# The first cross-attention's query preparation, taken in half tiles, with the next tile's first square and sum put ahead of a tile's logarithm and scaling

## The chip, the core and the metric

The kernel runs on one core of one Trainium2 chip. The metric is the device time of one execution in microseconds (us), as the median of three runs of the kernel before. Below, TensorE is PE, VectorE is DVE, ScalarE is ACT and GpSimd is POOL.

## The reference, cut to what matters

The program is a small Perceiver: six residual blocks over x of shape (64, 32, 128), that is 2048 tokens of 128 features. The change touches only the first block, a cross-attention of the tokens to a context of 257 keys, and in it only what is done once, before the loop over the context:

```python
def _l2norm(x):
    n = jnp.sqrt(jnp.sum(jnp.square(x), axis=-1, keepdims=True))
    return x / jnp.maximum(n, 1e-12)
...
Qn = _layernorm(Q, ln1_g, ln1_b)          # Q is already a layer norm of x
q = _split_heads(Qn @ wq, B, Nq)          # 16 heads of 64
qn = _l2norm(q)                           # every head of every token on its own
attn = jnp.einsum('bhqk,...', qn, kn)     # no softmax follows
...
```

So for each token there is one 128 by 1024 projection, sixteen sums of 64 squares, sixteen inverse roots, and a scaling of the 1024 results.

## The kernel before, in words

All features lie on partitions and tokens along the free dimension, in one array of 2048 tokens. `q_phase` (L2113) is the first of the program's blocks of code with its own order per engine. No planner is involved: each engine has a list of instructions written out in Python, and semaphores order the engines against each other. It is followed by a barrier, and then by `context_loop`, which needs everything that `q_phase` has made.

`q_phase` first does the double layer norm in four parts of 512 tokens. Then it goes through 16 tiles of 128 tokens. For tile t:

- PE, `queries(t)`: two products of 128x512 into the two banks of `q_ps[t % 2]` (L2197), after `q_scaled` says that tile t-2 has been scaled out of it.
- ACT, `square(t)`: two squares of 128x512, one for each bank, into `sq` (L2325).
- DVE, `norm(t)`: two sums over heads into `rq` (L2431), and a maximum against a floor on all 16 sums (L2435), here called the guard.
- ACT, `rsqrt(t)`: logarithm (L2330) and exponential (L2332) of the 16 sums: the inverse roots.
- DVE, `scale(t)`: one multiplication of 128x1024 out of PSUM into `qs` (L2440).
- PE, `turn(t)`: eight 128x128 transposes of `qs` into the only `t_ps` (L2212), after `qn_kept` says that tile t-1 has been copied out of it.
- ACT, `keep(t)`: the copy of `t_ps` into `qn` (L2336).

The orders in the loop are: PE `queries(t+2)`, `turn(t)`; ACT `square(t)`, `rsqrt(t)`, `keep(t-2)`; DVE `norm(t)`, `scale(t)`. Between the tiles lie other pieces, each at a fixed t. On ACT, after `rsqrt` and `keep`, these are exponentials of 128x512 of the layer norm (t = 2, 3, 5, 7, 10, 11), a copy `keep_wvo(1)` (t = 2), and the steps for the 257th key of the context (t = 3, 6, 8, 9, 13) and the high half of `wk` (t = 14). On DVE, after `scale`, they are two layer-norm steps of 128x512 (t = 3, 5), one such step (t = 6, 8, 11, 12), statistics and the affine step for the last key (t = 2, 4), its sum of squares (t = 9) and its scaling (t = 10), and the low half of `wk` (t = 15). On PE, after `turn`, they are `wvo_half(1)` (t = 0), small transposes (t = 4, 11), `last_keys` (t = 6, L2223), `last_values` (t = 13, L2240) and `own_scores(0)` (t = 14). After the loop come four groups of scores and outputs for the last key.

Ahead of the loop, PE does `queries(0)`, `queries(1)` and `wvo_half(0)`. `keep_wvo(0)` (L2341) on ACT stands after `rsqrt(1)`; PE's `wvo_half(1)` (L2204), which stands in the queue ahead of `queries(3)`, waits for it.

Of the kernel before, what the change touches and what calls it, by code (L numbers as in the profile page):

```python
# [10 lines left out]
BANK = 512  # L11
# [4 lines left out]
ACT = mybir.ActivationFunctionType  # L16
ALU = mybir.AluOpType
AX_X = mybir.AxisListType.X
# [33 lines left out]
def wait_past(eng, sem, value):  # L52

    if isinstance(value, int) and value <= 0:
        return
    eng.wait_ge(sem, value)
# [22 lines left out]
def bcast(ap, n):  # L79

    return ap.unsqueeze(2).broadcast_to([ap.shape[0], ap.shape[1], n])
# [2002 lines left out]
XH = 16  # L2084
XDH = 64
XC = XH * XDH // P
# [26 lines left out]
def q_phase(nc, sem, x_in, consts, dram, entry, w, vec, q_res, qn, wvo, wk_hi, wk_lo, craw, c_loaded):  # L2113


    with ExitStack() as inner:
        def sbi(name, shape, dt=F32):
            return inner.enter_context(nc.sbuf_tensor("x_" + name, shape, dt))
# [4 lines left out]
        q_ps, t_ps, m_ps = banks[0:2], banks[2], banks[3]  # L2123
# [4 lines left out]
        sq = sbi("sq", [P, 2, HALF])  # L2128
        qs = sbi("qs", [P, 2, HALF])
        rq = sbi("rq", [P, 2, XH])  # L2130
# [24 lines left out]
        tiles = TOK // P  # L2155
# [9 lines left out]
        with nc.Block() as block:  # L2165
# [18 lines left out]
            def _(pe):  # L2184
# [7 lines left out]

                def queries(t):
                    pe.wait_ge(xq_ready, 1 + t // per)
                    wait_past(pe, q_scaled, t - 1)
                    for j in range(2):
                        nc.tensor.matmul(q_ps[t % 2][:, j * BANK:(j + 1) * BANK], xq[:, t * P:(t + 1) * P],  # L2197
                                         w0[:, X_WQ + j * BANK:X_WQ + (j + 1) * BANK], start=True, stop=True).then_inc(q_ready, 1)

# [6 lines left out]
                    last.then_inc(wvo_ready, 1)  # L2206

                def turn(t):
                    pe.wait_ge(q_scaled, t + 1)
                    wait_past(pe, qn_kept, t)  # L2210
                    for c in range(XC):
                        last = nc.tensor.transpose(t_ps[:, c * P:(c + 1) * P], qs[:, t % 2, c * P:(c + 1) * P], ident[:, :])  # L2212
                    last.then_inc(q_turned, 1)

# [82 lines left out]
            def _(act):  # L2297
# [8 lines left out]
                def log_twice(p):  # L2306
                    act.wait_ge(ln_var, p + 1)
                    nc.scalar.activation(tmp[:, of(p)], ln_bank(p), ACT.Ln, scale=1.0 + 1e-5, bias=eps10).then_inc(ln_log, 1)
# [4 lines left out]
                def exp_twice(p):  # L2313
                    act.wait_ge(ln_log, (1, 2, 5, 6)[p])
                    nc.scalar.activation(tmp[:, of(p)], tmp[:, of(p)], ACT.Exp, scale=-0.5).then_inc(r12_done, 1)

                def exp_once(p):
                    act.wait_ge(ln_log, LOGS)
                    nc.scalar.activation(r1[:, of(p)], r1[:, of(p)], ACT.Exp, scale=-0.5).then_inc(r1_done, 1)

                def square(t):
                    for j in range(2):
                        act.wait_ge(q_ready, 2 * t + j + 1)
                        wait_past(act, ss_ready, 2 * (t - 2) + j + 1)
                        nc.scalar.activation(sq[:, t % 2, j * BANK:(j + 1) * BANK], q_ps[t % 2][:, j * BANK:(j + 1) * BANK],  # L2325
                                             ACT.Square).then_inc(q_squared, 1)

                def rsqrt(t):
                    act.wait_ge(ss_kept, t + 1)
                    nc.scalar.activation(rq[:, t % 2, :], rq[:, t % 2, :], ACT.Ln, scale=NORM_SCALE).then_inc(ss_log, 1)  # L2330
                    act.wait_ge(ss_log, t + 1)
                    nc.scalar.activation(rq[:, t % 2, :], rq[:, t % 2, :], ACT.Exp, scale=-0.5, bias=back8).then_inc(rq_done, 1)  # L2332

                def keep(t):
                    act.wait_ge(q_turned, t + 1)
                    nc.scalar.activation(qn[:, :, t * P:(t + 1) * P], t_ps[:, :].rearrange("p (c t) -> p c t", t=P),  # L2336
                                         ACT.Copy).then_inc(qn_kept, 1)
# [13 lines left out]
                log_once(0)  # L2351
                log_once(1)
                log_twice(2)
                square(0)
                log_twice(3)
                log_once(2)
                log_once(3)
                rsqrt(0)
                square(1)
                rsqrt(1)  # L2360
                keep_wvo(0)
                for t in range(2, tiles):
                    square(t)
                    rsqrt(t)
                    keep(t - 2)
                    if t == 2:
                        exp_twice(2)
                        keep_wvo(1)
                    if t == 3:
                        act.wait_ge(l_mv, 1)  # L2370
                        nc.scalar.activation(lrstd[:, :], lmv[:, 1:2], ACT.Ln, bias=eps5[0:B]).then_inc(l_log, 1)
                        act.wait_ge(l_log, 1)
                        nc.scalar.activation(lrstd[:, :], lrstd[:, :], ACT.Exp, scale=-0.5).then_inc(l_rstd, 1)
                        exp_twice(3)
                    if t == 5:
                        exp_once(0)
                    if t == 6:
                        act.wait_ge(l_turned, 1)
                        act.wait_ge(l_cleared, 2)
                        nc.scalar.activation(kn_last[:, :], m_ps[:, 0:B], ACT.Copy).then_inc(l_cols, 1)  # L2380
                        nc.scalar.activation(kn_cols[:, :, 16:32], m_ps[:, 0:B].rearrange("p (g b) -> p g b", b=16),
                                             ACT.Copy).then_inc(l_cols, 1)
                    if t == 7:
                        exp_once(1)
                    if t == 8:
                        act.wait_ge(l_keys, 1)
                        nc.scalar.activation(kl[:, :], m_ps[0:B, :], ACT.Square).then_inc(l_squared, 1)
                    if t == 9:
                        act.wait_ge(l_kept, 1)
                        nc.scalar.activation(rl[:, :], rl[:, :], ACT.Ln, scale=NORM_SCALE).then_inc(l_nlog, 1)  # L2390
                        act.wait_ge(l_nlog, 1)
                        nc.scalar.activation(rl[:, :], rl[:, :], ACT.Exp, scale=-0.5, bias=back8[0:B]).then_inc(l_rn, 1)
                    if t == 10:
                        exp_once(2)
                    if t == 11:
                        exp_once(3)
                    if t == 13:
                        act.wait_ge(l_kturned, 1)
                        for j in range(2):
                            r = slice(XDH * j, XDH * (j + 1))  # L2400
                            nc.scalar.activation(k_cols[r, :, :, j, :], m_ps[r, 0:XC * B].rearrange("p (c g b) -> p c g b", g=LGROUPS, b=16),
                                                 ACT.Copy).then_inc(l_kcols, 1)
                    if t == 14:
                        nc.scalar.activation(wk_hi[:, :], w0[:, X_WK:X_WK + XH * XDH], ACT.Copy).then_inc(wk_high, 1)
# [6 lines left out]
            def _(dve):  # L2411
# [12 lines left out]
                    dve.wait_ge(r1_done, p + 1)  # L2424
                    nc.vector.tensor_tensor(q_res[:, of(p)], q_res[:, of(p)], r1[:, of(p)], ALU.mult).then_inc(q_kept, 1)

                def norm(t):
                    wait_past(dve, q_scaled, t - 1)
                    for j in range(2):
                        dve.wait_ge(q_squared, 2 * t + j + 1)  # L2430
                        nc.vector.tensor_reduce(rq[:, t % 2, 8 * j:8 * j + 8],  # L2431
                                                sq[:, t % 2, j * BANK:(j + 1) * BANK].rearrange("p (h d) -> p h d", d=XDH), AX_X,
                                                ALU.add).then_inc(ss_ready, 1)
                    dve.wait_ge(ss_ready, 2 * t + 2)
                    nc.vector.tensor_scalar(rq[:, t % 2, :], rq[:, t % 2, :], NORM2_MIN, None, ALU.max).then_inc(ss_kept, 1)  # L2435

                def scale(t):
                    dve.wait_ge(rq_done, t + 1)
                    wait_past(dve, q_turned, t - 1)
                    nc.vector.tensor_tensor(qs[:, t % 2, :].rearrange("p (h d) -> p h d", d=XDH),  # L2440
                                            q_ps[t % 2][:, :].rearrange("p (h d) -> p h d", d=XDH),
                                            bcast(rq[:, t % 2, :], XDH), ALU.mult).then_inc(q_scaled, 1)

                for p in range(parts):
                    centre(p)
                normalise_twice(0)
                norm(0)
                normalise_twice(1)
                scale(0)
                norm(1)  # L2450
                scale(1)
                for t in range(2, tiles):
                    norm(t)
                    scale(t)
                    if t == 2:
                        dve.wait_ge(l_loaded, 16)
# [1060 lines left out]
```

## Time and profile before

| | |
|---|---|
| three runs | 2667.45, 2667.37, 2666.62 us; median 2667.37 us |
| profiled execution | 2665.31 us, span 2663.5 us |
| busy in the whole span | PE 2417.7 us (91%), DVE 2144.8 (81%), ACT 1882.7 (71%), POOL 791.0 (30%) |
| mean granted PE clock | 0.964 of full speed |
| `q_phase` | from the start to the barrier at about 109.9 us |
| its 16 tiles | scalings (L2440) start at 25.53 us (tile 0) to 90.73 us (tile 15) |

The page gives the share of busy time over the whole program, of which the changed stage is a twenty-fifth. The stage is read from its own stretch of the timeline. A row of the timeline is: start in us, duration in us, engine, line, operation, output <- inputs, shape, number of instructions merged, and in brackets the idle time of the engine before it and what ended that.

### The profile page before, as it was taken

Reading aid. Unit: us, or ns where it says so; the run is one execution under the profiler, and the core shown is the slowest. Engines: PE = TensorE matmul, PEld = TensorE weight load, DVE = VectorE, ACT = ScalarE, POOL = GpSimd, SP = SyncE. Lnnn points to the kernel's source line nnn. Section 1 sums busy time; section 2 is a strip of 40 time slices with the busy share of each in tenths; the row PEclk is TensorE's granted clock in tenths of the full one; section 3 lists DMA queues with packets and bytes.
Section 4 is the critical chain, followed back from the end, with each engine's and each line's share of the span. In section 5 each row is a group of like instructions: output and inputs, shape, how many; then the busy total and the mean of one; then the engine's idle time right before and its main releaser. Section 6 shows DMA issues by size and latency. Waiting matters only on the chain. (4 is left out here: it accounts for less than half of the span.)

```text
span 2663.5 us, 29165 instructions
## 1 busy us (share of the span) xinstructions
PE 2417.7 (91%) x9278; PEld 1353.6 (51%) x9278; DVE 2144.8 (81%) x2841; ACT 1882.7 (71%) x2673; POOL 791.0 (30%) x466
## 2 busy tenths in 40 slices
PE   7799999998799999999999999999866899746998
PEld 3467777674244444444444444444323677444776
DVE  5687787873899999999999999999857888486454
ACT  5565555553689888988988998888756777435444
POOL 0112112111344444444444444444400000000554
PEclk9899999999899999999999999999987899877999
DMA  2000000001000101001010100100000011310221
GB/s 73 13 17 18 20 17 17 20 1 51 37 0 0 40 1 40 0 0 40 0 40 0 40 0 0 40 0 0 0 12 23 32 39 40 98 38 15 79 65 48
DMA packets 40928, 67.74 MB, mean 25 GB/s; under 512 B 15129, under 2 KB 31833, under 8 KB 39641
## 3 DMA queue, kind: packets, MB, share of 16 engines
q1 hardware_dynamic: 40512, 64.13, 7.4%
q10 hardware_dynamic: 288, 2.10, 0.2%
q8 instruction: 58, 0.95, 0.2%
q14 instruction: 70, 0.57, 0.1%
HBM read 60.91 MB, written 5.31 MB: 25 GB/s over the span
## 5 line engine op out<-in xcount | busy, mean ns | idle before, releaser
L251 PE MATMUL a_ps<-a_x,a_w 128*128 128x512 f32 x1536 | 695.4, 597 | 25.4 <-DVE a_kf L599 12.8
L251 PEld LDWEIGHTS a_ps<-a_x,a_w 128*128 128x128 f32 x1536 | 291.4, 191 | 404.8 <-issue 368.0
L774 POOL TENSOR_TENSOR a_den<-a_qf,a_ksum 128x1024 f32<-128x1024 f32 x128 | 271.0, 2117 | 511.5 <-DVE a_qf L592 474.8
L777 POOL TENSOR_TENSOR a_num<-a_qf,a_kvsum 128x1024 f32<-128x1024 f32 x128 | 294.8, 2303 | 185.5 <-DVE a_kvsum L617 185.5
L2690 ACT ACTIVATE x_sqk<-x_b_k 128x512 f32<-128x512 f32 x256 | 152.9, 597 | 149.1 <-PE x_b_k L2602 142.6
L2766 DVE TENSOR_REDUCE x_rn<-x_sqk 128x8 f32<-128x512 f32 x256 | 174.3, 681 | 91.4 <-ACT x_sqk L2690 87.2
L262 PE MATMUL a_ps<-a_att,a_w 128*128 128x512 f32 x480 | 215.8, 592 | 0.0
L592 DVE SCALAR_TENSOR_TENSOR a_qf<-a_eq,a_qf 128x1024 f32<-128x1024 f32 x128 | 195.4, 1526 | 1.7
L2583 POOL TENSOR_TENSOR x_kn<-x_craw,x_w 128x256 f32<-128x256 f32 x64 | 47.0, 734 | 471.7 <-DVE x_craw L2755 450.2
L445 ACT ACTIVATE a_den<-a_den,consts 128x1024 f32<-128x1024 f32 x128 | 147.0, 1148 | 55.7 <-POOL a_den L774 55.7
L599 DVE SCALAR_TENSOR_TENSOR a_kf<-a_ek,a_ps 128x1024 f32<-128x1024 f32 x128 | 155.5, 1215 | 28.9 <-ACT a_ps L441 24.4
L611 DVE SCALAR_TENSOR_TENSOR a_ek<-a_ps,a_w,a_kf 128x1024 f32<-128x1024 f32 x128 | 163.2, 1275 | 10.2 <-PE a_ps L251 10.1
L440 ACT ACTIVATE a_ek<-a_ps,a_w 128x1024 f32<-128x1024 f32 x128 | 142.1, 1110 | 37.2 <-PE a_ps L251 31.0
L2602 PE MATMUL x_b_k<-x_wk_hi,x_kt_hi 128*128 128x512 f32 x256 | 156.7, 612 | 4.7 <-DVE x_kt_lo L2761 4.7
L624 DVE SCALAR_TENSOR_TENSOR a_att<-a_num,a_den 128x1024 f32<-128x1024 f32 x128 | 155.7, 1216 | 5.3 <-ACT a_den L447 4.3
L433 ACT ACTIVATE a_eq<-a_ps,a_w 128x1024 f32<-128x1024 f32 x128 | 142.0, 1109 | 23.4 <-PE a_ps L251 15.5
L605 DVE TENSOR_REDUCE a_ksum<-a_kf 128x32 f32<-128x1024 f32 x128 | 155.2, 1212 | 1.1
L617 DVE TENSOR_REDUCE a_kvsum<-a_ek 128x32 f32<-128x1024 f32 x128 | 155.1, 1212 | 0.6
L1437 POOL TENSOR_TENSOR m_hid_lo<-m_hid,m_hid_hi 128x1024 fp32r<-128x1024 f32 (+1 forms) x43 | 102.7, 2401 | 175.0 <-ACT m_hid_hi L1393 175.0
L262 PEld LDWEIGHTS a_ps<-a_att,a_w 128*128 128x128 f32 x480 | 91.2, 190 | 114.8 <-issue 114.8
L434 ACT ACTIVATE a_qf<-a_ps,a_w 128x1024 f32<-128x1024 f32 x128 | 142.3, 1112 | 0.0
L441 ACT ACTIVATE a_ps<-a_ps,a_w 128x1024 f32<-128x1024 f32 x128 | 138.6, 1082 | 0.0
(423 smaller groups left out, 5183.5 us busy)
## 6 DMA issues: line engine op xcount, KB each, us to landing
a_w<-layers SPq DMA_DIRECT2D x8, 2577.0 KB, 9.6
x_craw<-ctx SPq DMA_DIRECT2D x32, 256.0 KB, 2.7
y_cx<-ctx_t SPq DMA_DIRECT2D x16, 512.0 KB, 3.7
m_wb<-m_scratch SPq DMA_DIRECT2D x16, 512.0 KB, 3.9
n_w<-experts SPq DMA_DIRECT2D x8, 544.0 KB, 5.0
x_w<-xattn_w ACTq DMA_DIRECT2D x1, 1536.0 KB, 9.3
x_all<-x_t SPq DMA_DIRECT2D x4, 256.0 KB, 9.4
t_scratch<-t_q_t SPq DMA_DIRECT2D x4, 256.0 KB, 3.5
```

The source lines that it names most:

```text
L251: last = nc.tensor.matmul(bank(tile, j), col(par, part * HK + u * P, P), x[:, t0:t0 + BANK], start=True, stop=True)
L262: last = nc.tensor.matmul(bank(tile_t, j), col(par, C_WO + c * D, D), bank(att[:, half, c, :], j), start=(c == 0), stop=(c == CH - 1))
L592: nc.vector.scalar_tensor_tensor(out=qf[:, b, :], in0=eq[:, b, :], scalar=1.0, in1=qf[:, b, :], op0=ALU.add, op1=ALU.add).then_inc(q_feat, 1)
L599: nc.vector.scalar_tensor_tensor(out=kf[:, b, :], in0=ek[:, b, :], scalar=1.0, in1=tile_k[:, :], op0=ALU.min, op1=ALU.add).then_inc(k_feat, 1)
L605: nc.vector.tensor_reduce(ksum[:, b, :], by_batch(kf[:, b, :]), AX_X, ALU.add).then_inc(k_summed, 1)
L611: nc.vector.scalar_tensor_tensor(out=ek[:, b, :], in0=tile_v[:, :], scalar=bias(par, C_BV + u), in1=kf[:, b, :], op0=ALU.add, op1=ALU.mult ...
L617: nc.vector.tensor_reduce(kvsum[:, b, :], by_batch(ek[:, b, :]), AX_X, ALU.add).then_inc(kv_summed, 1)
L624: nc.vector.scalar_tensor_tensor(out=att[:, half, c, :], in0=num[:, b, :], scalar=1.0, in1=den[:, b, :], op0=ALU.mult, op1=ALU.mult).then_ ...
L774: nc.gpsimd.tensor_tensor(by_batch(den[:, b, :]), by_batch(qf[:, b, :]), bcast(ksum[:, b, :], S), ALU.mult).then_inc(d_ready, 1)
L777: nc.gpsimd.tensor_tensor(by_batch(num[:, b, :]), by_batch(qf[:, b, :]), bcast(kvsum[:, b, :], S), ALU.mult).then_inc(n_ready, 1)
L2602: last = nc.tensor.matmul(b_k[n % 2][:, :], a[:, b % 4, t], k[:, f], start=(p == 0), stop=(p == 2))
L2766: nc.vector.tensor_reduce(rn[:, b % 4, 8 * c:8 * c + 8], sqk[:, n % 2, :].rearrange("p (h d) -> p h d", d=XDH), AX_X, ALU.add).then_inc(n_ ...
```

## The change

`queries` waits half by half: half j of tile t+2 waits until half j of tile t has been scaled. `scale` is two multiplications of 128x512, each with its own increment of `q_scaled`. `turn` waits for `q_scaled` at every transpose, for the first half at the first four and for the second half at the other four. `square`, `norm` are called for one half at a time, and the guard is a function of its own. The order of ACT in a round of the loop becomes: second square of t, `keep(t-2)`, first square of t+1, `rsqrt(t)`, other pieces. That of DVE becomes: second sum of t, guard of t, first sum of t+1, `scale(t)`, other pieces. Ahead of the loop, the first square of tile 2 stands before `rsqrt(1)`, and the first sum of tile 2 before `scale(1)`. PE's order is as before.

```diff
 def queries(t):
     pe.wait_ge(xq_ready, 1 + t // per)
-    wait_past(pe, q_scaled, t - 1)
     for j in range(2):
+        wait_past(pe, q_scaled, 2 * (t - 2) + j + 1)
         nc.tensor.matmul(q_ps[t % 2][:, j * BANK:(j + 1) * BANK], ...)
...
 def turn(t):
-    pe.wait_ge(q_scaled, t + 1)
     wait_past(pe, qn_kept, t)
     for c in range(XC):
+        pe.wait_ge(q_scaled, 2 * t + 1 + c // (XC // 2))
         last = nc.tensor.transpose(t_ps[:, c * P:(c + 1) * P], ...)
...
-square(1)
+square(1, 0)
+square(1, 1)
+square(2, 0)
 rsqrt(1)
 keep_wvo(0)
 for t in range(2, tiles):
-    square(t)
+    square(t, 1)
+    keep(t - 2)
+    if t + 1 < tiles:
+        square(t + 1, 0)
     rsqrt(t)
-    keep(t - 2)
...
 def scale(t):
     dve.wait_ge(rq_done, t + 1)
     wait_past(dve, q_turned, t - 1)
-    nc.vector.tensor_tensor(qs[:, t % 2, :]..., q_ps[t % 2][:, :]..., bcast(rq[:, t % 2, :], XDH), ALU.mult).then_inc(q_scaled, 1)
+    for j in range(2):
+        c, h = slice(j * BANK, (j + 1) * BANK), slice(j * (XH // 2), (j + 1) * (XH // 2))
+        nc.vector.tensor_tensor(qs[:, t % 2, c]..., q_ps[t % 2][:, c]..., bcast(rq[:, t % 2, h], XDH), ALU.mult).then_inc(q_scaled, 1)
...
-norm(1)
+norm(1, 0)
+norm(1, 1)
+guard(1)
+norm(2, 0)
 scale(1)
 for t in range(2, tiles):
-    norm(t)
+    norm(t, 1)
+    guard(t)
+    if t + 1 < tiles:
+        norm(t + 1, 0)
     scale(t)
```

## Rows read from the trace of the kernel before

**Rows 1.** Windows: the 16-tile loop and one stretch in it, busy us (instructions) per engine, PEclk

```profile
32.35:90.73 58.38, 42.88 (x261) 24.36 (x263) 42.65 (x68) 39.43 (x83) 0.00 (x0) 0.97 0.00 1
70.00:73.50 3.50, 3.38 (x11) 2.52 (x12) 2.85 (x6) 2.06 (x6) 0.00 (x0) 0.54 0.00 0
```

**Rows 2.** Timeline of tiles 9 and 10: start, duration, engine, line

```profile
63.28 1.22 DVE L2440 TENSOR_TENSOR x_qs<-x_pa,x_rq 128x1024 f32<-128x1024 f32 x1 [0.62 <-ACT x_rq L2332]
64.42 1.20 DVE L2477 TENSOR_REDUCE x_rl<-x_kl 64x16 f32<-64x1024 f32 x1
...
66.32 1.05 ACT L2325 ACTIVATE x_sq<-x_pa 128x512 f32<-128x512 f32 x2
66.99 1.28 DVE L2431 TENSOR_REDUCE x_rq<-x_sq 128x8 f32<-128x512 f32 x2 [1.17 <-ACT x_sq L2325]
68.31 0.17 DVE L2435 TENSOR_SCALAR x_rq<-x_rq 128x16 f32<-128x16 f32 x1
68.52 0.21 ACT L2330 ACTIVATE x_rq<-x_rq 128x16 f32<-128x16 f32 x1 [1.14 <-DVE x_rq L2435]
68.76 0.31 ACT L2332 ACTIVATE x_rq<-x_rq,consts 128x16 f32<-128x16 f32 x1
68.98 1.00 ACT L2336 ACTIVATE x_qn<-x_pa 128x1024 f32<-128x1024 f32 x1
69.10 1.23 DVE L2440 TENSOR_TENSOR x_qs<-x_pa,x_rq 128x1024 f32<-128x1024 f32 x1 [0.62 <-ACT x_rq L2332]
69.88 0.62 ACT L2319 ACTIVATE x_s_own<-x_s_own 128x512 f32<-128x512 f32 x1
...
70.12 1.94 PE L2212 MATMUL x_pa<-consts,x_qs 128*128 128x128 f32 x8 [3.04 <-ACT x_qn L2336]
```

**Rows 3.** Timeline: the scalings of tiles 2 and 15

```profile
32.35 1.23 DVE L2440 TENSOR_TENSOR x_qs<-x_pa,x_rq 128x1024 f32<-128x1024 f32 x1 [0.62 <-ACT x_rq L2332]
...
90.73 1.23 DVE L2440 TENSOR_TENSOR x_qs<-x_pa,x_rq 128x1024 f32<-128x1024 f32 x1 [0.62 <-ACT x_rq L2332]
```

**Rows 4.** One line: a 128x512 multiplication out of PSUM in the later context loop

```profile
L2776 DVE TENSOR_TENSOR x_sc<-x_b_a,x_rn x128: 679/681/692, 134.3 to 603.9; 128x512 f32<-128x512 f32 x128
```

**Rows 5.** Timeline: PE from a product of four passes to its reader on DVE

```profile
97.61 1.98 PE L2259 MATMUL x_pa<-x_s_own,x_vl 128*128 128x512 f32 x4
...
99.63 0.69 DVE L2496 TENSOR_TENSOR x_q_res<-x_q_res,x_pa 128x512 f32<-128x512 f32 x1 [1.19 <-PE x_pa L2259]
```

**Rows 6.** Timeline of PE: `last_keys`, and the queries of two tiles in succession

```profile
56.73 1.93 PE L2223 MATMUL x_pa<-x_w,x_kn_last 128*64 128x512 f32 x4
...
58.59 1.98 PE L2197 MATMUL x_pa<-x_w,x_xq 128*128 128x512 f32 x4
...
61.29 1.88 PE L2197 MATMUL x_pa<-x_w,x_xq 128*128 128x512 f32 x4
```

**Rows 7.** Timeline ahead of the loop: `queries(2)`, `keep_wvo(0)`, `queries(3)`

```profile
27.15 1.98 PE L2197 MATMUL x_pa<-x_w,x_xq 128*128 128x512 f32 x4
...
28.64 1.01 ACT L2341 ACTIVATE x_wvo<-x_pa 128x1024 f32<-128x1024 f32 x1
...
31.91 1.98 PE L2197 MATMUL x_pa<-x_w,x_xq 128*128 128x512 f32 x4
```

**Rows 8.** Timeline: pieces between tiles on DVE (t = 3, 4) and ACT (t = 13)

```profile
38.49 0.68 DVE L2418 TENSOR_TENSOR x_xq<-x_q_res,x_tmp 128x512 f32<-128x512 f32 x1
...
39.75 1.28 DVE L2431 TENSOR_REDUCE x_rq<-x_sq 128x8 f32<-128x512 f32 x2
...
43.69 0.28 DVE L2468 TENSOR_TENSOR x_ctl<-x_ctl,x_w 64x128 f32<-64x128 f32 x1
...
82.18 1.19 ACT L2401 ACTIVATE x_k_cols<-x_pa 64x512 f32<-64x512 f32 x2
```

**Rows 9.** Timeline near the end: `turn(13)`, and weight loads of `last_values` behind it

```profile
87.23 1.07 PE L2212 MATMUL x_pa<-consts,x_qs 128*128 128x128 f32 x8 [2.02 <-ACT x_qn L2336]
...
88.22 3.43 PEld L2240 LDWEIGHTS x_pa<-x_wvo,x_kn_cols 128*32 128x32 f32 x128 [0.17 <-issue]
```

More of the change, by code:

```diff
@@ L2319, in exp_once, with square @@
                     nc.scalar.activation(r1[:, of(p)], r1[:, of(p)], ACT.Exp, scale=-0.5).then_inc(r1_done, 1)
[L2321 to L2326, printed above, removed]
+                def square(t, j):
+                    act.wait_ge(q_ready, 2 * t + j + 1)
+                    wait_past(act, ss_ready, 2 * (t - 2) + j + 1)
+                    nc.scalar.activation(sq[:, t % 2, j * BANK:(j + 1) * BANK], q_ps[t % 2][:, j * BANK:(j + 1) * BANK],
+                                         ACT.Square).then_inc(q_squared, 1)
                 def rsqrt(t):
@@ L2353, in _ @@
                 log_twice(2)
-                square(0)
+                square(0, 0)
+                square(0, 1)
                 log_twice(3)
@@ L2425, in normalise_once, with norm, guard @@
                     nc.vector.tensor_tensor(q_res[:, of(p)], q_res[:, of(p)], r1[:, of(p)], ALU.mult).then_inc(q_kept, 1)
[L2427 to L2433, printed above, removed]
+                def norm(t, j):
+                    wait_past(dve, q_scaled, 2 * (t - 1))
+                    dve.wait_ge(q_squared, 2 * t + j + 1)
+                    nc.vector.tensor_reduce(rq[:, t % 2, 8 * j:8 * j + 8],
+                                            sq[:, t % 2, j * BANK:(j + 1) * BANK].rearrange("p (h d) -> p h d", d=XDH), AX_X,
+                                            ALU.add).then_inc(ss_ready, 1)
+                def guard(t):
                     dve.wait_ge(ss_ready, 2 * t + 2)
@@ L2439, in scale @@
                     wait_past(dve, q_turned, t - 1)
-                    nc.vector.tensor_tensor(qs[:, t % 2, :].rearrange("p (h d) -> p h d", d=XDH),
-                                            q_ps[t % 2][:, :].rearrange("p (h d) -> p h d", d=XDH),
-                                            bcast(rq[:, t % 2, :], XDH), ALU.mult).then_inc(q_scaled, 1)
+                    for j in range(2):
+                        c, h = slice(j * BANK, (j + 1) * BANK), slice(j * (XH // 2), (j + 1) * (XH // 2))
+                        nc.vector.tensor_tensor(qs[:, t % 2, c].rearrange("p (h d) -> p h d", d=XDH),
+                                                q_ps[t % 2][:, c].rearrange("p (h d) -> p h d", d=XDH),
+                                                bcast(rq[:, t % 2, h], XDH), ALU.mult).then_inc(q_scaled, 1)
                 for p in range(parts):
@@ L2446, in _ @@
                 normalise_twice(0)
-                norm(0)
+                norm(0, 0)
+                norm(0, 1)
+                guard(0)
                 normalise_twice(1)
                 scale(0)
-                norm(1)
+                norm(1, 0)
+                norm(1, 1)
+                guard(1)
+                norm(2, 0)
                 scale(1)
                 for t in range(2, tiles):
-                    norm(t)
+                    norm(t, 1)
+                    guard(t)
+                    if t + 1 < tiles:
+                        norm(t + 1, 0)
                     scale(t)
```

## The prediction

> **What bounds the kernel now.** I read the stage's windows first, then one tile of the timeline, then single lines for prices. The loop over 16 tiles runs from the scaling of tile 2 at 32.35 us to that of tile 15 at 90.73 us [rows 3], so 13 rounds take 58.38 us, 4.49 each. In that stretch no engine is full: PE is busy 42.88 us, DVE 42.65, ACT 39.43 [rows 1]. The limit is a ring. Tile 10 shows it [rows 2]: ACT's two squares start at 66.32, DVE's first sum at 66.99 (0.67 later; DVE had idled 1.17), the guard at 68.31 (1.32), the logarithm at 68.52 (0.21; ACT had idled 1.14), the exponential at 68.76 (0.25), the copy `keep` at 68.98 (0.21), and the next piece on ACT at 69.88 (0.90, less than the copy's 1.00 since neighbours overlap). The next squares come after that. The round without other pieces is 0.67 + 1.32 + 0.21 + 0.25 + 0.21 + 0.90 = 3.56 us; all that ACT does between tiles is added to it in full, while DVE's pieces mostly fit into its waits. ACT waits for DVE's sums in each round and DVE for ACT's squares.
>
> **What the change does to a round.** Prices first. The scaling of 128x1024 lasts 1.22 and lets the next DVE instruction start after 1.14 (63.28 to 64.42 [rows 2]). A 128x512 multiplication of the same form out of PSUM lasts 0.68 [rows 4]; with the same overlap of 0.08 it takes 0.60, so two halves hold DVE for 1.21, 0.07 more than before. A sum alone is taken as 0.64 to the next instruction (two fill 1.28) and as 0.70 up to the guard that needs it. The logarithm follows the guard after 0.21, the exponential follows that after 0.25, and the scaling starts 0.34 after the exponential [rows 2]. Half of a tile's queries is two of four passes of 0.43 (1.98 for four, overlapped), and a reader starts 0.04 after their end (97.61 to 99.63 is 2.02, [rows 5]), so a half is readable 2.02 - 0.86 = 1.16 after its start.
>
> After the change three rings compete, each counted from one scaling to the next.
> - Ring A, DVE and the roots: two halves 1.21, DVE's piece x, second sum 0.70, guard to logarithm 0.21, exponential 0.25, scaling 0.34: 2.71 + x.
> - Ring B, through PSUM: first half done 0.68, query half 1.16, first square to its sum 0.67, sum to scaling 0.64: 3.15. The first sum of t+1 now stands in DVE's queue ahead of the scaling of t, so the scaling waits for it; behind it wait both halves, and behind those PE's queries.
> - Ring C, ACT: exponential to next 0.21, ACT's piece a, second square 0.53, copy 0.90, then first square to sum 0.67, sum to scaling 0.64, less the lead of the scaling over the exponential: 0.55 where the exponential followed the first square, 0.34 where it followed the guard. That is 2.40 + a or 2.61 + a.
>
> PE itself needs 2.70 for the queries of a tile and a turn (58.59 to 61.29 [rows 6]), so it fits below all three.
>
> The pieces: two layer-norm steps hold DVE 1.26 (38.49 to 39.75 [rows 8]); one such step 0.61, as a half scaling; three small steps about 0.9 (0.28 each, with 0.03 between [rows 8]); a scaling of 1024 columns 1.14. On ACT an exponential of 512 is taken as 0.53, like a square; a copy of 1024 as 0.90 to 0.95; the two copies at t = 13 as 1.22 (1.19 busy [rows 8]). Each round is then the longest ring:
>
> t = 2: C with a = 0.53 + 0.90, 3.85. t = 3: A with 1.26, 3.97. t = 4: A with 0.9, 3.61. t = 5: A, 3.97. t = 6: A with 0.61, 3.32. t = 7: B, in which `last_keys` (1.93 [rows 6]) holds PE ahead of the next queries and some 0.5 of it is slack, 4.55. t = 8: A, 3.32. t = 9: the last key's sums go DVE to ACT and back, as before: two halves 1.21, sum to guard 1.24, then 0.20, 0.25 and 0.21 to ACT's squares (before: 63.28 to 66.32 is 3.04, now 3.11), square 0.53, copy 0.90, 0.67, 0.64: 5.85. t = 10: A with 1.14, 3.85. t = 11 and 12: A, 3.32 each. t = 13: C with 1.22, 3.83. t = 14, with no next tile: 0.21 + 0.95 + 0.67 + 0.70 + 0.21 + 0.25 + 0.34 - 0.55 = 2.78. The sum is 49.5 us against 58.38: 8.9 less.
>
> **Ahead of the loop** it loses. `queries(2)` start at 27.15 [rows 7] behind `wvo_half(0)`, as before. The first square of tile 2 now stands ahead of tile 1's logarithm: square at 27.15 + 1.16 = 28.31, logarithm 28.84, exponential 29.09, `keep_wvo(0)` 29.30 instead of 28.64 [rows 7]. PE's `wvo_half(1)` waits for that copy, and `queries(3)` come behind it, 3.27 after the copy as before (31.91 - 28.64): 32.57. The first square of tile 3, which now stands ahead of tile 2's logarithm, is at 32.57 + 1.16 = 33.73, its sum at 34.40, the scaling of tile 2 at 35.04 instead of 32.35: 2.7 later. What ACT has ready by then (second square of tile 2, first copy) is done in the wait.
>
> **The end.** `turn(13)` starts at 87.23 in the profile, and behind it PE runs `last_values`, `turn(14)`, `own_scores(0)`, `turn(15)` and the groups of the last key in one row, which the change leaves as they are. It waits for the copy of tile 12. After the change the scaling of tile 13 starts at 35.04 + 42.9 (rounds 2 to 12) = 77.9; its exponential 0.34 before at 77.6; ACT's pieces 0.21 + 1.22, the second square 0.53: copy at 79.55; `turn(13)` 1.14 later (68.98 to 70.12 [rows 2]) at 80.7. That is 6.5 earlier than 87.23 [rows 9]. Coarse roundings and the low clock below cost a little: I take 6.4. No DMA lies in the way: the loads of the stage are all issued at its start, and the context loop behind the barrier starts from what this stage leaves. So the saving passes through: 2665.31 - 6.4 = 2658.9 us for the profiled execution. The median of the runs is 2.06 above that execution, so the predicted median is 2667.37 - 6.4 = 2661.0 us.
>
> Costs with two bounds. The seven added waits in a turn are for events that have mostly happened. Above, one costs 0.17: the gap in front of `last_values`' first weight load, behind a wait [rows 9]. Below, 0: with two waits ahead of each turn, queries and a turn still fit in 2.70, that is four passes of 0.43 and eight small transposes. I take 0, being the row for this same instruction, and keep 8 x 0.17 for the range. A half scaling could cost up to 0.69 to the next [rows 4], 0.09 more per half; that takes 0.18 from about nine rounds of ring A, 1.6 us; below, 0.57 (half of 1.14) would give 0.7 us. PE's clock fell to 0.54 for 3.5 us after the long wait at t = 9 [rows 1], and the turn there took 1.94 instead of about 1.05 [rows 2]; after the change that wait is still there, and ring B passes through PE. One such spell costs nothing (hidden by ring A's 0.7 slack at t = 10) to 1 us. The clock behind the barrier may also step at other moments: 1 us either way.
>
> One rule speaks against the change. The whole loop's busy row has DVE at 73% and ACT at 68% [rows 1]. The Trainium skill, "Perfetto Trace Analysis", Identifying the Most-Contended Engine, says to look for the engine with the highest occupancy and to improve that one first; DVE is one of the two highest here, and the change gives it more work. By the rule alone nothing is gained, and 16 x 0.07 = 1.1 us is lost. The waits of 1.14 and 1.17 in a tile [rows 2] disagree: occupancy is not yet what bounds the loop.
>
> **Rivals.**
> 1. Half the gain. Ring B binds: if the wait between the two query halves makes a half readable 0.4 later than counted, ring B is 3.55; four rounds of 3.32 gain 0.23 each and the start of the loop 0.4 to 0.8, and the dearer half scaling above adds 1.6. Gain 3 to 4: 2663.5. For it: no row shows a query started by a half; against: the passes are separate instructions.
> 2. No change, by the rule above: ring A with more DVE work per round, and the loss ahead of the loop, eat all: 2668.5. Against it are DVE's waits.
> 3. Slower: PE becomes the bound through the waits in the turns. At 0.17 each a turn holds PE 1.36 longer and a round cannot be shorter than 2.70 + 1.36 = 4.06. Rounds t = 2 to 14 then add to about 57, 7.5 more than counted; 0.6 comes ahead of the loop and 2.7 for the two turns after `last_values`: 10.8 - 6.4 = 4.4 slower, 2671.8. It decides from about 0.12 per wait. For it: the gap of 0.17; against: the 2.70.
> 4. Slower by more: PE runs the loop at half clock. 2 x 2.70 x 13 = 70.2 us against 58.4, plus 2.7: 14 slower, 2682. Against it: 0.97 granted over the loop [rows 1], with longer PE waits than after the change.
>
> **How the numbers follow.** Forecast 0.68, rival 1 0.18, rival 2 0.06, rival 3 0.06, rival 4 0.02. The forecast's own range is 4.5 to 8.5 us of gain: 2658.9 to 2662.9. For eight in ten I add what rival 1 spans and a little above, 2658.5 to 2666.5. A measurement of this kernel tells about 0.2% from no change, 5.3 us. The forecast's gain is below that in a little over a tenth of its cases, so faster 0.60; same takes those cases, rivals 1 and 2 and half of rival 3, 0.35; slower the other half and rival 4, 0.05.
>
> **What would show it.** In the profile of the changed kernel: scalings as pairs of 0.68; tile 2's first at about 35, later than before, tile 15's at 84.5; rounds near 3.3 where DVE has one piece and near 4.0 where it has two; ACT's waits before the logarithm much below 1.14; turns still of 1.05. A round of 4 everywhere with longer turns shows rival 3; 0.5 in the granted clock over the loop shows rival 4. The forecast is wrong if `turn(13)` does not start near 81, or if it does and the barrier at 109.9 does not come 6 us earlier.

## The result, and the profile after

The changed kernel took 2660.06 us (median of 8 runs, 2655.99 to 2666.19) beside 2666.99 us of the kernel before (8 runs, 2664.66 to 2668.24). The ratio is 0.9975, with a 95% interval of 0.9966 to 0.9984: 6.7 us faster, and clear of no change. The forecast was 6.4 us, to 2661.0 us. The profiled execution took 2657.94 us, against 2665.31.

The changed kernel's page: its span, then busy us, share and instructions of each engine.

```profile
span 2656.1 us, 29174 instructions
...
PE 2419.6 (91%) x9257; PEld 1357.0 (51%) x9278; DVE 2144.5 (81%) x2857; ACT 1883.3 (71%) x2673; POOL 791.4 (30%) x466
```

Nothing of this tells where 7.4 us of span went: PE, DVE, ACT and POOL are busy as long as before, to 2 us. The window of the 16-tile loop does, here of the changed kernel in the columns of [rows 1]:

```profile
34.55:83.85 49.30, 40.08 (x269) 23.35 (x271) 42.56 (x81) 39.13 (x81) 0.00 (x0) 1.00 0.01 1
```

The 13 rounds take 49.30 us instead of 58.38, with as much busy time on DVE (42.56 and 42.65). DVE is now busy 86% of the loop instead of 73%. The waits of both kernels around the loop (30 to 92 us before, 30 to 86 us after, so that the wait ahead of tile 2's scaling is in them), in total us, number, longest, say which idle time went. First the kernel before, then the changed one:

```profile
ACT x_rq L2330 <- DVE x_rq L2435: 17.9, 14, 1.7
...
DVE x_qs L2440 <- ACT x_rq L2332: 8.7, 14, 0.6
...
DVE x_rq L2431 <- ACT x_sq L2325: 7.1, 9, 1.5
```

```profile
DVE x_rq L2434 <- ACT x_sq L2324: 7.4, 7, 2.4
PE x_pa L2197 <- DVE x_qs L2447: 7.4, 10, 1.1
ACT x_sq L2324 <- PE x_pa L2197: 5.2, 6, 1.8
...
ACT x_rq L2329 <- DVE x_rq L2440: 3.2, 7, 0.8
...
DVE x_qs L2447 <- ACT x_rq L2331: 0.6, 1, 0.6
```

ACT's wait for the guard falls from 17.9 to 3.2 us, since copy and first square now lie in it. DVE's wait for the inverse roots falls from 8.7 to 0.6: the first sum of the next tile fills it. In their place stand other waits: PE's for the first half of a scaling (7.4 us), ACT's for a query half (5.2). DVE's wait for squares stays as it was in sum (7.1 and 7.4), but 5.5 us of it now lie in three places: ahead of tile 2's scaling (2.4), behind `last_keys` in round 7 (1.9) and at the last key's sums in round 9 (1.2). A round is the time from the scaling of tile t to that of tile t+1. Round 11 of the changed kernel, which answers to [rows 2], shows the new ring:

```profile
70.65 1.29 DVE L2447 TENSOR_TENSOR x_qs<-x_pa,x_rq 128x512 f32<-128x512 f32 x2
...
71.49 1.96 PE L2197 MATMUL x_pa<-x_w,x_xq 128*128 128x512 f32 x4 [1.01 <-DVE x_qs L2447]
...
71.86 0.68 DVE L2429 TENSOR_TENSOR x_q_res<-x_q_res,x_s_own 128x512 f32<-128x512 f32 x1
72.45 0.68 DVE L2434 TENSOR_REDUCE x_rq<-x_sq 128x8 f32<-128x512 f32 x1
72.62 0.60 ACT L2324 ACTIVATE x_sq<-x_pa 128x512 f32<-128x512 f32 x1
73.16 0.17 DVE L2440 TENSOR_SCALAR x_rq<-x_rq 128x16 f32<-128x16 f32 x1
73.28 1.04 PE L2212 MATMUL x_pa<-consts,x_qs 128*128 128x128 f32 x8
73.32 0.69 DVE L2434 TENSOR_REDUCE x_rq<-x_sq 128x8 f32<-128x512 f32 x1
73.37 0.22 ACT L2329 ACTIVATE x_rq<-x_rq 128x16 f32<-128x16 f32 x1 [0.15 <-DVE x_rq L2440]
73.62 0.31 ACT L2331 ACTIVATE x_rq<-x_rq,consts 128x16 f32<-128x16 f32 x1
73.96 1.29 DVE L2447 TENSOR_TENSOR x_qs<-x_pa,x_rq 128x512 f32<-128x512 f32 x2
```

DVE goes from scaling to scaling without a hole: two halves, a layer-norm step, a sum, the guard, a sum. That is 3.31 us. PE starts the queries 0.84 after the scaling began, while its second half runs. The turn takes 1.04 with eight waits in it.

Ahead of the loop the changed kernel loses, as [rows 7] let expect. Its rows there:

```profile
26.94 1.99 PE L2197 MATMUL x_pa<-x_w,x_xq 128*128 128x512 f32 x4
...
28.11 0.60 ACT L2324 ACTIVATE x_sq<-x_pa 128x512 f32<-128x512 f32 x1 [1.84 <-PE x_pa L2197]
28.60 0.21 ACT L2329 ACTIVATE x_rq<-x_rq 128x16 f32<-128x16 f32 x1
...
29.05 1.01 ACT L2340 ACTIVATE x_wvo<-x_pa 128x1024 f32<-128x1024 f32 x1
...
30.11 2.05 PE L2204 MATMUL x_pa<-x_w 64*128 64x128 f32 x16 [0.31 <-ACT x_wvo L2340]
...
32.09 1.98 PE L2197 MATMUL x_pa<-x_w,x_xq 128*128 128x512 f32 x4
33.25 0.60 ACT L2324 ACTIVATE x_sq<-x_pa 128x512 f32<-128x512 f32 x1 [1.80 <-PE x_pa L2197]
...
34.55 1.28 DVE L2447 TENSOR_TENSOR x_qs<-x_pa,x_rq 128x512 f32<-128x512 f32 x2
```

Tile 2's scaling begins at 34.55 instead of 32.35 [rows 3], with ACT idle for 1.80 before a square whose query half stands behind `wvo_half(1)`. The end, for `turn(13)` (87.23 in [rows 9]) and the first instruction of DVE behind the barrier, of the changed kernel and then of the kernel before:

```profile
79.97 1.05 PE L2212 MATMUL x_pa<-consts,x_qs 128*128 128x128 f32 x8
...
102.62 0.87 DVE L2758 BATCH_NORM_STATS2 x_stats<-x_craw 128x6 f32<-128x128 f32 x4 [0.32 <-PEq L2165]
```

```profile
109.89 0.87 DVE L2743 BATCH_NORM_STATS2 x_stats<-x_craw 128x6 f32<-128x128 f32 x4 [0.32 <-PEq L2165]
```

`turn(13)` is 7.26 earlier and the next stage 7.27: the saving passes the end of the stage undiminished. From there to the end of the span both kernels take the same to 0.1 us, 2553.6 (2663.5 - 109.89) and 2553.5 (2656.1 - 102.62).

### The profile page after: what moved, and what is told of

It reads as the page before. It is cut to its first block and busy times, and to the rows that moved or that the text cites. A ratio compares the mean times of both kernels' runs of the same rounds, so it can differ in the third digit from the quotient of the medians.

```text
span 2656.1 us, 29174 instructions
## 1 busy us (share of the span) xinstructions
PE 2419.6 (91%) x9257; PEld 1357.0 (51%) x9278; DVE 2144.5 (81%) x2857; ACT 1883.3 (71%) x2673; POOL 791.4 (30%) x466
```

## The experiments

In each profile the first scaling starts at another time (24.3 to 25.7 us), since the first loads land differently; so the stage is measured from there. Gains are against the kernel before, and the ratio is that of whole runs. A stage row is one profiled execution; a ratio is taken over 5 to 10 runs of a kernel and the runs of the kernel before beside them (medians 2666.99 us for the change, 2667.32 for e1 to e4, 2666.37 for e5 to e7).

| kernel | first scaling to `turn(13)` | to the next stage | gain there | ratio of run times, 95% interval |
|---|---|---|---|---|
| before | 61.70 | 84.36 | | |
| changed | 54.64 | 77.29 | 7.1 | 0.9975 (0.9966 to 0.9984) |
| e1 halves only | 61.73 | 84.42 | -0.1 | 1.0002 (0.9992 to 1.0013) |
| e2 copy ahead only | 57.79 | 80.45 | 3.9 | 0.9973 (0.9960 to 0.9985) |
| e3 whole scaling | 58.07 | 80.70 | 3.7 | 0.9985 (0.9975 to 0.9995) |
| e4 last key's sums earlier | 52.93 | 75.59 | 8.8 | 0.9962 (0.9950 to 0.9975) |
| e5 sum behind scaling | 58.70 | 81.40 | 3.0 | 0.9992 (0.9982 to 1.0001) |
| e6 `wvo_half(1)` in the loop | 53.17 | 75.83 | 8.5 | 0.9969 (0.9957 to 0.9981) |
| e7 spread | 50.31 | 72.97 | 11.4 | 0.9955 (0.9942 to 0.9969) |

The stage's gain lies in the interval of the ratio but for e2, where that means 4.0 to 10.7 us and the stage gains 3.9. By run times e2 can't be told from the change; only the stage's rows tell them apart.

**e1, the halves alone.** The order of before, with the divided scaling, and the waits of `queries` and `turn` by halves as in the change:

```diff
 def scale(t):
-    nc.vector.tensor_tensor(...128x1024...).then_inc(q_scaled, 1)
+    for j in range(2):
+        nc.vector.tensor_tensor(...128x512...).then_inc(q_scaled, 1)
```

> The order of before on ACT and DVE, but scaling, queries and turns by halves. Theory (the rings): the ring of before runs from ACT's squares over DVE's sums to the roots and the copy and never passes through PE, so an earlier start of a query half is worth nothing; two halves hold DVE 0.07 us longer per tile, mostly in its waits. turn(13) starts at 87.2 (up to 0.7 later), the barrier at 109.9 to 110.6, time within 1 us of before. Rival (the halves themselves bring the gain, by earlier queries and turns): turn(13) at 84 or earlier, time 3 us or more below before.

The loop's window in this kernel, beside 58.38 us before:

```profile
32.52:90.96 58.44, 43.21 (x265) 24.42 (x267) 43.38 (x81) 39.44 (x83) 0.00 (x0) 0.97 0.00 1
```

58.44 us, and a ratio of 1.0002. The rival falls: a query that starts earlier is worth nothing while the ring doesn't pass PE. DVE is busy 0.73 us longer in the loop, but not all of that lies in its waits. Rounds 3, 4, 5, 10 and 12 are 4.56, 4.19, 4.56, 4.43 and 3.91 instead of 4.51, 4.13, 4.50, 4.37 and 3.85, 0.29 longer together. Round 6 hides it, with 3.91 instead of 4.23: in the profile of before one sum there started 1.14 behind its square instead of 0.67, and why is open. Those five rounds are at the limit of DVE's own order, already in the kernel before, whose round 12 shows no wait of DVE for a square:

```profile
77.56 1.23 DVE L2440 TENSOR_TENSOR x_qs<-x_pa,x_rq 128x1024 f32<-128x1024 f32 x1 [0.62 <-ACT x_rq L2332]
78.70 0.68 DVE L2425 TENSOR_TENSOR x_q_res<-x_q_res,x_s_own 128x512 f32<-128x512 f32 x1
79.30 1.27 DVE L2431 TENSOR_REDUCE x_rq<-x_sq 128x8 f32<-128x512 f32 x2
...
81.41 1.23 DVE L2440 TENSOR_TENSOR x_qs<-x_pa,x_rq 128x1024 f32<-128x1024 f32 x1 [0.62 <-ACT x_rq L2332]
```

Scaling, step, two sums, guard and roots follow each other in 3.85 us, which is the 3.26 + x that e2 counts with, for a step x of 0.60.

**e2, the copy ahead alone.** Before, with one line moved:

```diff
 square(t)
+keep(t - 2)
 rsqrt(t)
-keep(t - 2)
```

> Before, with one line moved: on ACT the copy of tile t-2 stands ahead of the logarithm of tile t; squares, sums and the scaling as before, whole. Theory: ACT's copy of 0.90 us then lies beside DVE's two sums, and the round is set by DVE: whole scaling 1.14, its piece x, sums to guard 1.32, 0.21, 0.25, 0.34, that is 3.26 + x, against the 3.56 plus ACT's pieces of before and 2.71 + x (at least 3.3) of the change. Nothing is lost ahead of the loop. I add the rounds up to turn(13) at 82.0 (81 to 83) and the barrier at 104.7: 5 us faster than before, some 2 us short of the change. Rival (what counts is that the next tile's first square and sum stand ahead; the copy only swaps places): gain of 2 us or less, turn(13) at 85 or later.

A late round of this kernel, and its `queries(2)`:

```profile
78.82 1.23 DVE L2440 TENSOR_TENSOR x_qs<-x_pa,x_rq 128x1024 f32<-128x1024 f32 x1 [0.62 <-ACT x_rq L2332]
...
80.61 1.28 DVE L2431 TENSOR_REDUCE x_rq<-x_sq 128x8 f32<-128x512 f32 x2 [0.56 <-ACT x_sq L2325]
80.88 1.03 ACT L2336 ACTIVATE x_qn<-x_pa 128x1024 f32<-128x1024 f32 x1
...
82.13 0.22 ACT L2330 ACTIVATE x_rq<-x_rq 128x16 f32<-128x16 f32 x1 [0.22 <-DVE x_rq L2435]
```

```profile
25.89 3.47 PE L2197 MATMUL x_pa<-x_w,x_xq 128*128 128x512 f32 x4
```

The copy lies beside the sums, and ACT's wait for the guard is 0.22 where [rows 2] have 1.14. The stage gains 3.9 us of the 5 expected. 0.9 of the rest is that in this execution `queries(2)` ran 3.47 us instead of 1.98 (granted clock 0.81 from 24 to 33 us): tile 2's scaling follows tile 1's after 4.46 instead of 3.58. The gain comes from rounds 2, 6, 7, 8, 13 and 14, by 0.2 to 0.9 each. Rounds 3, 4, 5, 10 and 12 stay as they were to 0.02, since DVE's order sets them. The rival (2 us or less) falls. By the stage's rows one moved line is worth over half of the change.

**e3, the scaling undivided,** in the change's order.

```diff
 def scale(t):
-    for j in range(2):
-        nc.vector.tensor_tensor(...128x512...).then_inc(q_scaled, 1)
+    nc.vector.tensor_tensor(...128x1024...).then_inc(q_scaled, 1)
```

> The change with its scaling undivided (one multiplication of 128x1024, queries and turns wait for the whole of it), its new order kept. Theory: ring B (scaling, query half, first square, its sum, next scaling) grows from 3.31 as the changed kernel's trace has it to 3.85, because the queries start 0.54 later; rounds bound by DVE's pieces shrink by 0.07. No round but the last is under 3.8; turn(13) at 82.8 (82.2 to 83.4) instead of 79.97, the barrier at 105.4, 4 to 4.5 us faster than before. Rival (the order alone brings the gain, halves are worth nothing): turn(13) at 80.0, 7 us faster than before.

Rounds 2 to 13 of this kernel are 3.79 to 3.89 but for three: 7 (4.65), 9 (5.69) and 10 (4.75). Queries of round 12, then of round 10, and the window of the latter:

```profile
77.60 1.95 PE L2197 MATMUL x_pa<-x_w,x_xq 128*128 128x512 f32 x4 [0.33 <-DVE x_qs L2445]
```

```profile
69.06 3.62 PE L2197 MATMUL x_pa<-x_w,x_xq 128*128 128x512 f32 x4 [1.40 <-DVE x_qs L2445]
```

```profile
64.00:74.00 10.00, 7.09 (x25) 3.53 (x24) 7.23 (x12) 7.27 (x16) 0.00 (x0) 0.83 0.00 0
```

The queries start 1.36 after the scaling began (76.24 to 77.60) instead of 0.84, and no round but the last is under 3.79: ring B, as expected to 0.06. Round 10 is 0.9 longer, because the granted clock fell there (0.83 over the 10 us) and a tile's queries took 3.62 us, in the ring. So the halves are worth 3.4 us in the new order, 0.9 of it the clock's in this one execution, and nothing in the old one.

**e5, the early sum undone,** the early square kept (ahead of the loop the first sum of tile 2 and `scale(1)` change places in the same way):

```diff
 guard(t)
-if t + 1 < tiles:
-    norm(t + 1, 0)
 scale(t)
+if t + 1 < tiles:
+    norm(t + 1, 0)
```

> The change, with DVE's first sum of tile t+1 put behind the scaling of t instead of ahead of it; the squares on ACT stay ahead. Theory: the sum then leaves the time in which DVE waits for the roots and lies between the scaling and the next second sum, so that DVE's ring is 3.35 + x instead of 2.71 + x, and ring B loses it (3.06). Rounds with one step of DVE near 3.95, with two near 4.6; turn(13) at 85.0 (84.3 to 85.7) instead of 79.97, the barrier at 107.6; 2.3 us faster than before, 5 slower than the change. Rival (the early square on ACT is what counts, or the scaling gains as much by not waiting for the sum): turn(13) within 1 of 80.

Round 11 of this kernel on DVE:

```profile
73.91 1.29 DVE L2447 TENSOR_TENSOR x_qs<-x_pa,x_rq 128x512 f32<-128x512 f32 x2 [0.62 <-ACT x_rq L2331]
...
75.11 0.68 DVE L2434 TENSOR_REDUCE x_rq<-x_sq 128x8 f32<-128x512 f32 x1
75.71 0.68 DVE L2429 TENSOR_TENSOR x_q_res<-x_q_res,x_s_own 128x512 f32<-128x512 f32 x1
76.31 0.68 DVE L2434 TENSOR_REDUCE x_rq<-x_sq 128x8 f32<-128x512 f32 x1
77.02 0.18 DVE L2440 TENSOR_SCALAR x_rq<-x_rq 128x16 f32<-128x16 f32 x1
```

The wait of 0.62 for the roots is back, and the sum lies in DVE's ring: 3.91 (73.91 to 77.82), 3.95 expected, and 4.56 for the rounds with two steps. 4.1 us of the change's 7.1 are gone, and by run times e5 can't be told from the kernel before (0.9982 to 1.0001). Rounds 3, 4, 5, 10 and 12 are 4.56, 4.19, 4.56, 4.43 and 3.91, as long as in e1: where DVE's order sets the round, the rest of the change gains nothing without the early sum. So the scaling's waiting for the next tile's sum (ring B) is cheaper than having that sum after it. The early square was not taken out by itself; the early sum needs it.

**e4, the last key's sums earlier.**

```diff
-if t == 8:
-    normalise_once(1)
-if t == 9:
+if t == 9:
+    normalise_once(1)
+if t == 8:
     dve.wait_ge(l_squared, 1)
     nc.vector.tensor_reduce(rl[:, :], ...)
```

> The change, with DVE's sums for the last key after the scaling of tile 8 instead of tile 9, and the layer-norm step of tile 8 after tile 9. Theory: the round of tile 9 is 5.85 because ACT stands in its queue waiting for these sums; ACT's square of them is done by 58.4 in the changed kernel, before tile 8's scaling ends, so DVE needn't wait. Round 8 becomes 2.71 + 1.33 = 4.04, round 9 about 3.3: together 1.9 less. turn(13) at 78.1, the barrier at 100.7, 1.9 us faster than the change, 9 faster than before. Rival (the late part is set by PE or by the clock, not by these rounds): turn(13) stays within 0.5 of 80.0.

In the changed kernel ACT stood before the last key's logarithm; in this one it comes without a wait. The changed kernel first:

```profile
63.70 0.21 ACT L2394 ACTIVATE x_rl<-x_rl 64x16 f32<-64x16 f32 x1 [2.67 <-DVE x_rl L2494]
```

```profile
60.89 0.20 ACT L2394 ACTIVATE x_rl<-x_rl 64x16 f32<-64x16 f32 x1
```

Rounds 8 and 9 are 4.03 and 3.31 instead of 3.30 and 5.76, 1.7 us less, and the stage gains 1.7 on the change (1.9 expected).

**e6, `wvo_half(1)` in the loop.**

```diff
 # PE
+if t == 3:
+    wvo_half(1)
 turn(t)
-if t == 0:
-    wvo_half(1)
-if t == 4:
+if t == 5:
     turn_last_key()
 # ACT: keep_wvo(1) at t == 5 instead of t == 2
```

> The change, with PE's wvo_half(1) moved from behind turn(0) to between queries(5) and turn(3), the copy keep_wvo(1) to round 5 and PE's small transposes of the last key to round 5. Theory: what is lost ahead of the loop, 2.4 us, is queries(3) standing behind wvo_half(1). With the move queries(3) start at 30.2 instead of 32.09, the scaling of tile 2 at 32.7 instead of 34.55, round 2 takes 3.3 instead of 3.76, and the round after the move 0.5 more. turn(13) at 78.2, the barrier at 100.8, 1.8 us faster than the change. Rival (the loss ahead of the loop is the first square of tile 2 standing ahead of tile 1's logarithm, or shorter rounds eat it up again): turn(13) within 0.5 of 80.

`queries(3)`, the scaling of tile 2, the moved products, and a later tile's queries:

```profile
30.34 1.96 PE L2197 MATMUL x_pa<-x_w,x_xq 128*128 128x512 f32 x4 [0.43 <-DVE x_qs L2447]
...
32.77 1.28 DVE L2447 TENSOR_TENSOR x_qs<-x_pa,x_rq 128x512 f32<-128x512 f32 x2
...
38.75 2.05 PE L2204 MATMUL x_pa<-x_w 64*128 64x128 f32 x16
...
65.85 3.64 PE L2197 MATMUL x_pa<-x_w,x_xq 128*128 128x512 f32 x4 [0.87 <-DVE x_qs L2447]
```

With the products out of the way the queries start at 30.34 and the loop at 32.77, as expected to 0.15. So 1.9 of the 2.4 us lost ahead of the loop were `queries(3)` behind `wvo_half(1)`. The other 0.5 stays (from tile 0's scaling to tile 2's it is 7.34 here, 6.82 before): tile 1's scaling comes 4.08 after tile 0's instead of 3.24, since it now stands behind tile 2's first square and sum, and only part of that is made good at tile 2. To that extent the rival holds. The gain on the change is 1.5 instead of 1.8; 0.4 is a slow spell of PE in round 10 (3.64, round 4.21 instead of 3.83).

**e7, spread.** e4 and e6 together, and DVE's pieces where a round is long anyway:

```diff
-if t == 3:
-    normalise_twice(2)
 if t == 4:
+    normalise_twice(2)
+if t == 3:
     ... the last key's affine step
-if t == 5:
+if t == 7:
     normalise_twice(3)
 # ACT: exp_once(0) at t == 6 instead of t == 5
```

> The move of wvo_half(1), the last key's sums after tile 8, and DVE's pieces put where a round is long anyway: the last key's affine step in round 3, two layer-norm steps in round 4 (where wvo_half(1) delays the queries) and two in round 7 (where last_keys hold PE), none in round 5; the exponential of round 5 goes to round 6. Theory: each round is the longest of the rings, so pieces cost nothing where another ring is longer: rounds 2 to 7 3.3, 3.6, 4.5, 3.3, 3.3, 4.6, and round 9 3.3. With the earlier start of the loop turn(13) at 75.9, the barrier at 98.5, 4.1 us faster than the change, 11 faster than before. Rival (PE becomes the bound in the middle, or its clock falls): turn(13) at 78 or later.

```profile
74.99 1.06 PE L2212 MATMUL x_pa<-consts,x_qs 128*128 128x128 f32 x8
...
97.65 0.87 DVE L2758 BATCH_NORM_STATS2 x_stats<-x_craw 128x6 f32<-128x128 f32 x4 [0.32 <-PEq L2165]
```

The rounds from tile 2 are 3.26, 3.59, 4.45, 3.26, 3.58, 4.33, 4.03, 3.32, 3.83, 3.32, 3.38, 3.73 and 2.78. Rounds 6 and 7 miss what was expected by 0.3 (3.58 for 3.3, 4.33 for 4.6); the others named hold to 0.05. The stage gains 4.3 us on the change (4.1 expected, 75.9 for `turn(13)`). The median was 2654.64 us beside 2666.37 of before, a ratio of 0.9955 (0.9942 to 0.9969): the largest gain here, though by run times e4 and e6 overlap with it.

## Why the prediction was right

The median was forecast at 2661.0 us and is 2660.06. `turn(13)` was worked out to start 6.5 us earlier and starts 7.26 earlier; 0.2 of that is luck, an earlier start of the profiled execution.

*The ring of before.* Right for six of the 13 rounds: 3.56 plus ACT's pieces gives rounds 2, 7, 8, 11, 13 and 14 to 0.02 (5.00, 4.09, 4.47, 4.09, 4.80 and 4.52), and e2 shortens rounds by moving the copy into ACT's wait. Wrong for rounds 4, 5, 10 and 12, and in round 3 only as long as another: these are DVE's own 3.26 + x, so DVE's pieces did not mostly fit into its waits there (e1, e2). Round 9 goes by the last key's sums, and round 6 (4.23) by neither. The misreading cost nothing, because the 58.38 was measured and not added up, and because DVE's order was one of the rings counted after the change: there it falls to 2.71 + x, since the early sum leaves it (e5).

*The rounds.* Predicted from the prices of [rows 2, 4, 5, 8], and measured in the changed kernel:

| round | 2 | 3 | 4 | 5 | 6 | 7 | 8 | 9 | 10 | 11 | 12 | 13 | 14 | sum |
|---|---|---|---|---|---|---|---|---|---|---|---|---|---|---|
| predicted | 3.85 | 3.97 | 3.61 | 3.97 | 3.32 | 4.55 | 3.32 | 5.85 | 3.85 | 3.32 | 3.32 | 3.83 | 2.78 | 49.5 |
| measured | 3.76 | 3.96 | 3.60 | 3.97 | 3.31 | 4.61 | 3.30 | 5.76 | 3.83 | 3.31 | 3.39 | 3.72 | 2.78 | 49.30 |

The terms of round 2 add to 3.83, not 3.85.

*Half scalings* were priced at 0.60 each; a pair fills 1.29 and frees DVE after 1.21 (70.65 to 71.86). Right.

*Ring B* was mis-sized, behind cover. It was priced at 3.15, and measures 3.26 where it stands alone (e7, round 5) and 3.31 in round 11: PE starts 0.83 to 0.84 after the scaling began, not at the half's end at 0.68. In rounds with one step on DVE, ring A has the same 3.32, so it cost nothing. Rival 1 needed 0.4 more there; it was 0.16 at most.

*Ahead of the loop* 2.7 was forecast, and it was 2.4 from scaling to scaling (tile 0 to 2: 9.22 instead of 6.82). The 3.27 from `keep_wvo(0)` to `queries(3)` was taken over from before, but 0.23 of it was PE's turn of tile 0, which now ends before the copy does: it is 3.04 (29.05 to 32.09). e6 shows that this path is most of the loss, not all.

*The end* follows `turn(13)` to 0.01, as said. Its forecast of 80.7 was 0.7 late: 0.2 from an earlier start of the execution, 0.3 ahead of the loop, 0.1 in rounds 2 to 12, 0.1 from tile 13's scaling to the turn (2.62 instead of 2.76; half of that is the scaling, 0.41 and not 0.34 behind its exponential).

*The waits in the turns* cost nothing: a turn takes 1.04 to 1.09, in the loop of before 1.04 to 1.07 but for the one of 1.94. Rival 3 falls. *The clock* stayed at 1.00 over the whole loop in this profile, where [rows 1] have 0.54 for 3.5 us; where it fell in other kernels, it cost 0.4 (e6) and 0.9 (e3), within the 0 to 1 us allowed. Rival 4 falls.

*The rule on the most-contended engine* (the Trainium skill, "Perfetto Trace Analysis", Identifying the Most-Contended Engine) would have had the kernel 1.1 us slower. The change gave DVE more instructions and gained, since the loop was bound by waits between the engines; rival 2 falls. With 86% after the change, and no hole in a round such as the eleventh, DVE may now be the engine that the rule names rightly; no run takes work off DVE, so that is not shown.

## What to carry to other kernels

When no engine is full, write down the ring of waits that closes a round, with start-to-start times, and then the rings that stand next; the round after a change is the longest of them, and each piece of work is free only as far as another ring is longer. Do it for each round: here ACT's ring set six rounds and DVE's five, and what shortened one (e2's copy) left the other as it was. Halving a step pays when the ring passes its reader: here nothing in the old order and about 2.5 us in the new. Look also at what a reordered first round puts behind a long instruction of another engine: here 1.9 us went there, of the 9.1 that the loop gained.

## What was not expected

The granted clock did not fall at the same places in each kernel's profile. With PE waiting for a copy in round 9 in each, the 10 us from 64 to 74 had 1.00 in the changed kernel (a wait of 1.84 us), 0.83 in e6 (also 1.84) and e3 (1.25), and 0.66 in e2 (1.82), so the length of that wait alone does not decide it; in e2 even `queries(2)` ran at little over half the speed (3.47 us). What decides this was not tested. Behind the barrier, where all kernels do the same, the spans are 2553.3 to 2553.8 for five of them (before, changed, e1, e5, e7), but 2554.7 in e6, 2555.1 in e4, 2556.5 in e2 and 2559.8 in e3. In e3's profile the stretch from 500 to 600 us behind the barrier has a clock of 0.91, in the changed kernel's 0.95. That points the way of the 6 us; how much of them it makes is not shown. e3's profiled execution was also the slowest of its ten (2667.47 us, median 2663.91), which is why a saving of a few us is better read from the stage's own rows than from one execution's time.
